# A linear-attention and expert layer on eight cores: state rows, loads and the output stage in another order

## The diff under test

- `stage_DE`: the eight state rows of a main chunk are issued right behind the output matmuls, ahead of the norm's Ln and Exp and of the Wo matmuls, where they stood behind them. In the prefix they use three PSUM banks where they used six. Row 0 waits for all eight diagonals of a chunk, where each row waited for its own.
- `stage_A_blk`: the load of the next tokens in the prefix waits for the end of the projections, as the squares do; it waited for nothing but the load before.
- The extra buffers s_w4 and s_w5 go; the first quarters of Wv and Wg come through the ring.
- `stage_G` is issued right behind the experts, where it stood in the middle of the next stage's B.
- The factor 1/16 moves from the eviction of q into the bias of an Exp; s_eb has one copy where it had two; some small buffers move.

```diff
-    def stage_A_blk(x_src, t0, blk, cpar, load_w, sq_w=()):
+    def stage_A_blk(x_src, t0, blk, cpar, ext_w):
...
-        g_dma(bsl[:, :, :], _rearr(rows), wait=[(gx, gx.n)] + list(load_w), sem=gx)
+        g_dma(bsl[:, :, :], _rearr(rows), wait=[(gx, gx.n)] + list(ext_w), sem=gx)
...
-    def stage_DE(prefix, tpms, qbm=None, kbm=None, epar=0):
+    def stage_DE(prefix, tpms, qbm=None, kbm=None):
...
-            def state_rows(c=c):
-                nonlocal scpy, dgv
-                for r in range(NKC):
-                    rr = rot2p if (prefix and r % 2 == 1) else rot2
-                    pS, w2 = rr.next()
-                    mm(pS[:, :], s_diag[:, r, :], s_S[:, r, :], start=True,
-                       stop=False, wait=w2 + [dgv[r]])
...
-            if prefix:
-                state_rows()
+            for r in range(NKC):
+                pS, w2 = rot2.next()
+                mm(pS[:, :], s_diag[:, r, :], s_S[:, r, :], start=True, stop=False,
+                   wait=w2 + ([(ve, dgv)] if r == 0 else []))
...
+            scpy = (sc, sc.n)
+            if c + 1 < NCH:
+                dgv = diag_build(c + 1)
             if not prefix:
                 s_op(lambda e: e.activation(
                     out=s_gsc[:, 84:88], in_=s_gsc[:, 80:84],
...
                 f1m = (ve, ve.n)
-                state_rows()
...
-        sqw = [(ve, ve.n)]
+        demark = [(te, te.n), (ve, ve.n)]
...
-        blks = [stage_A_blk(nsrc, nt0, b, ncp, (), sq_w=sqw)
-                for b in range(NBLK)]
+        blks = [stage_A_blk(nsrc, nt0, b, ncp, demark) for b in range(NBLK)]
         xnm = stage_A_xpose(blks, (te, te.n))
-        if st == cfg.NPST - 1:
-            g_dma(s_w4[:, :, :], _rearr(Wv[:, 0:512]),
-                  wait=[(ve, ve.n), (sc, sc.n), (te, te.n)], sem=gs4)
-            g_dma(s_w5[:, :, :], _rearr(Wg[:, 0:512]),
-                  wait=[(tg[0], tg[0].n), (te, te.n)], sem=gs5)
-            wu_pref[0] = ((s_w4, (gs4, gs4.n)), (s_w5, (gs5, gs5.n)))
-        stage_DE(True, tpms, epar=cpar)
+        stage_DE(True, tpms)
...
-        if wu_pref[0] is not None:
-            dedv = wu_pref[0]
-            wu_pref[0] = None
-            pv = pg2 = None
-        else:
-            dedv = (None, None)
-            pv = wu_next(Wv[:, 0:512])
-            pg2 = wu_next(Wg[:, 0:512])
+        pv = wu_next(Wv[:, 0:512])
+        pg2 = wu_next(Wg[:, 0:512])
...
-        pend_G[0] = (t0, cpar)
-    emit_pend_G()
+        stage_G(t0, cpar)
```

More of the change, by code:

```diff
@@ L182, in build @@
                   at=big0 + attn_sz + DV * 2 + 2048)
-    s_diag = alloc("s_diag", [128, NKC, 128], BF16, at=jb_off + 4096)
-    s_wgk2 = alloc("s_wgk2", [16, NKC, 128], BF16, at=jb_off + 2048)
+    s_diag = alloc("s_diag", [128, NKC, 128], BF16, at=jb_off + 2048 + 1024)
+    s_wgk2 = alloc("s_wgk2", [16, NKC, 128], BF16, at=jb_off + 2048 + 1024)
     wslot = [alloc(f"s_w{i}", [128, 4096], BF16) for i in range(4)]
@@ L202, in build @@
     s_xntm = alloc("s_xntm", [128, 2, 4, D], BF16, at=offs["s_kd"])
-    s_w4 = alloc("s_w4", [128, NDC, 512], BF16, at=offs["s_qg"])
-    s_w5 = alloc("s_w5", [128, NDC, 512], BF16, at=offs["s_kd"])
     s_hfm = alloc("s_hfm", [128, NDC, ST], BF16, at=si0)
@@ L210, in build @@
     s_jf = alloc("s_jf", [128, 1024], F32, at=si0 + 16384 + 8192 + 4096)
-    s_eb = alloc("s_eb", [128, 2, NKC, NCH], F32)
+    s_eb = alloc("s_eb", [128, NKC, NCH], F32)
     s_cols = alloc("s_cols", [128, 2, 8, NTC], F32)
@@ L227, in build @@
     c_os = alloc("c_os", [128, 128], F32)
-    c_or1 = alloc("c_or1", [1, 128], BF16)
+    c_or1 = alloc("c_or1", [1, 512], BF16)
     s_gateb = alloc("s_gateb", [1, NE], BF16)
@@ L257, in build @@
     pl = mksem("pl")
-    gs4 = mksem("gs4")
-    gs5 = mksem("gs5")
     xd = mksem("xd")
@@ L336, in build @@
     rot2 = Rot([pc_, pd, pf2[:, 512:1024]])
-    rot2p = Rot([pf1[:, 0:512], pf1[:, 512:1024], pf2[:, 0:512]])
     g_dma(c_idf[:, :], identf)
@@ L344, in build @@
     g_dma(s_rms[:, :], rms_c)
-    g_dma(c_or1[0:1, :], onesrow[0:1, 0:128])
+    g_dma(c_or1[0:1, :], onesrow)
     g_dma(s_gateb[:, :], gatebr)
@@ L365, in stage_A_blk @@
                 wait=[(gx, gw), (gd, cm)] +
-                     (([(tg[par], tg[par].n)] + list(sq_w)) if i == 0 else []))
+                     (([(tg[par], tg[par].n)] + list(ext_w)) if i == 0 else []))
             v_op(lambda e, b=bsl, q=q, i=i, tc=tc: e.reduce_sum(
@@ L412, in stage_A_xpose, with stage_A @@
         return xnm
-    def stage_A(x_src, t0, cpar):
-        blks = [stage_A_blk(x_src, t0, blk, cpar, ()) for blk in range(NBLK)]
+    def stage_A(x_src, t0, cpar, ext_w=()):
+        blks = [stage_A_blk(x_src, t0, blk, cpar, ext_w) for blk in range(NBLK)]
         return stage_A_xpose(blks, None)
@@ L434, in load_B_smalls, with stage_B @@
         return gd.n
-    def stage_B(gw, gate, xnm, epar=0, stop=None, mid=None,
-                pf2g=False):
+    def stage_B(gw, gate, xnm, stop=None):
         if stop == "Bs":
@@ L445, in stage_B @@
                        start=(dc == 0), stop=False,
-                       wait=([(gd, gw), xnm[tc // 4]] +
-                             ([(sc, sc.n)] if (tc == 0 and pf2g) else []))
-                       if dc == 0 else [])
+                       wait=[(gd, gw), xnm[tc // 4]] if dc == 0 else [])
                 mm(pf2[:, tc * 4:(tc + 1) * 4], ones1, s_gateb[:, :],
@@ L537, in stage_B @@
             wfm_pending[0] = (ve, ve.n)
-        if mid is not None:
-            mid()
         eqms = []
@@ L561, in stage_B @@
             s_op(lambda e, hf=hf: e.activation(
-                out=s_eb[:, epar, hf * 4:(hf + 1) * 4, :],
+                out=s_eb[:, hf * 4:(hf + 1) * 4, :],
                 in_=s_bb[:, hf * 4:(hf + 1) * 4, 127::128],
@@ L567, in stage_B @@
                 out=s_Eq[:, hf * 4:(hf + 1) * 4, :], in_=s_bb[:, hf * 4:(hf + 1) * 4, :],
-                func=ACT.Exp, scale=1.0 / GN))
+                func=ACT.Exp, scale=1.0 / GN, bias=s_cv[:, 1:2]))
             eqms.append((sc, sc.n))
@@ L571, in stage_B, with proj_fm @@
         return eqms, emms
-    def proj_fm(dst, Wd, gate_sb, eq_marks, jb_ok=None, evscale=None):
+    def proj_fm(dst, Wd, gate_sb, eq_marks, jb_ok=None):
         first = True
@@ L604, in proj_fm @@
                 s_op(lambda e, ps=ps, jb=jb: e.activation(
-                    out=jb, in_=ps[:, :], func=ACT.Identity,
-                    scale=1.0 if evscale is None else evscale),
+                    out=jb, in_=ps[:, :], func=ACT.Identity),
                     wait=[(te, te.n)] + ew + firstjb +
@@ L618, in proj_fm, with proj_tm @@
         return bmarks
-    def proj_tm(dst, Wd, act, vm, pre_slot=None, ev_w=(), ded=None):
+    def proj_tm(dst, Wd, act, vm, pre_slot=None, ev_w=()):
         first = True
@@ L623, in proj_tm @@
         for q4 in range(4):
-            if q4 == 0 and ded is not None:
-                wview, gwait = ded
-                slot = None
-            else:
[L628 to L631, removed]
+            slot = pre_slot if (q4 == 0 and pre_slot is not None) \
+                else wu_next(Wd[:, q4 * 512:(q4 + 1) * 512])
+            gw = gsl[slot].n
             for tc in range(NTC):
@@ L635, in proj_tm @@
                     mm(ps[:, :], s_xn[:, dc, tc * 128:(tc + 1) * 128],
-                       wview[:, dc, :],
+                       slotv(slot, NDC, 512)[:, dc, :],
                        start=(dc == 0), stop=(dc == NDC - 1),
-                       wait=(w0 + [gwait] +
+                       wait=(w0 + [(gsl[slot], gw)] +
                              ([vm] if first else [])) if dc == 0 else [],
@@ L649, in proj_tm, with stage_C @@
                         out=dst[:, tc, q4 * 512:(q4 + 1) * 512], in_=ps[:, :],
-                        func=act), wait=[(te, te.n)] + evw)
-                    evw = []
+                        func=act), wait=[(te, te.n)])
                     rot.done(sc)
[L653 to L657, removed]
+            wu_done(slot)
+    def stage_C(prefix, eq_marks, em_marks, pre=(None, None)):
         vm = (te, te.n)
-        proj_tm(s_v, Wv_p if prefix else Wv, None, vm, pre_slot=pre[0],
-                ded=ded[0])
+        proj_tm(s_v, Wv_p if prefix else Wv, None, vm, pre_slot=pre[0])
         if not prefix:
             proj_tm(s_silu, Wg, ACT.Silu, vm, pre_slot=pre[1],
-                    ev_w=g_marks[0], ded=ded[1])
+                    ev_w=g_marks[0])
         qbm = None
         if not prefix:
-            qbm = proj_fm(s_qg, Wq, s_Eq, eq_marks, jb_ok=eq_marks[1],
-                          evscale=1.0 / 16.0)
+            qbm = proj_fm(s_qg, Wq, s_Eq, eq_marks, jb_ok=eq_marks[1])
         kbm = proj_fm(s_kd, Wk_p if prefix else Wk, s_Em, em_marks,
@@ L676, in stage_C @@
                     in0=s_kd[:, kc, c * 128:(c + 1) * 128],
-                    scalar1=s_eb[:, epar, kc, c:c + 1], scalar2=None,
-                    op0=ALU.mult),
+                    scalar1=s_eb[:, kc, c:c + 1], scalar2=None, op0=ALU.mult),
```

(59 more changed lines are left out.)

## What the kernel has to compute

```python
xn = _layernorm(x)
# attention
q, k, v = x @ Wq, x @ Wk, x @ Wv
g = log_sigmoid(x @ Wgk1 @ Wgk2 + bgk2) / 16
# per chunk, bb = cumsum(g)
qg = qb * exp(bb) * scale;  kd = kb * exp(-bb)
A = where(mask, qg @ kd.T, 0)
o = A @ vb + qg @ S
S = S * exp(b_last)[..., None] + (kb * exp(b_last - bb)).T @ vb
o = o * rsqrt(mean(o * o) + EPS) * rms_w
o = (o * silu(x @ Wg)) @ Wo
# experts: h = relu(LN(xn @ w1 + b1)); out = LN(h @ w2 + b2), top-2 softmax weights
x = x + attention(xn) + experts(xn)
```

## The kernel as it stood

| | us |
|---|---|
| time, median of 3 runs | 2700.13 |
| time of the profiled execution | 2698.79 |
| its span on the slowest core (cores 2677.2 to 2697.2) | 2697.2 |
| TensorE busy (matmul) | 1534.0 (57%) |
| VectorE busy | 951.7 (35%) |
| ScalarE busy | 880.0 (33%) |
| mean granted TensorE clock on that core | 0.792 of full |

### Profiler output for the unedited kernel

The page is one execution under the profiler, slowest core; times in us unless marked ns, Lnnn a source line. Parts: engine busy times, 40 slices in busy tenths (PEclk is TensorE's granted clock), DMA queues, the critical chain, the costliest instruction groups (busy, mean ns, idle before and its releaser), DMA issues.

```text
span 2697.2 us, 25538 instructions; the slowest of 8 cores (2677.2 to 2697.2 us)
## 1 busy us (share of the span) xinstructions
PE 1534.0 (57%) x6272; PEld 581.5 (22%) x6272; DVE 951.7 (35%) x2139; ACT 880.0 (33%) x1617; POOL 106.9 (4%) x152
## 2 busy tenths in 40 slices
PE   1291539244698066559596562199236556966850
PEld 0040104111243022213132220044112112322210
DVE  2432433253402334333335352421233341154253
ACT  1410732164234123215353333313313213533531
POOL 1000000000000000000000000000000001000000
PEclk9696759676799588869897785599668878977975
DMA  8041233144144210145364743034310106455213
GB/s 129 0 79 28 36 48 63 24 71 64 17 63 69 41 24 16 24 63 87 68 108 67 119 70 106 19 48 68 62 28 17 24 9 96 76 85 85 49 33 124
DMA packets 258285, 155.32 MB, mean 58 GB/s; under 512 B 173016, under 2 KB 242648, under 8 KB 258144
## 3 DMA queue, kind: packets, MB, share of 16 engines
q0 software_dynamic: 84576, 94.96, 22.9%
q1 hardware_dynamic: 168960, 41.96, 8.9%
q10 hardware_dynamic: 4608, 16.78, 1.8%
HBM read 198.04 MB, written 8.39 MB: 77 GB/s over the span
## 4 chain that ended last, share of the span: by engine, by line
PE 50%; DVE 21%; DMA 11%; issue 8%; ACT 7%; DVEq 2%; SPq 1%; ACTq 0%; POOL 0%; POOLq 0%
PE pa L291 21%; PE pb L291 19%; PE pf L291 8%; DVE s_bb L550 4%; DMA s_kgT<-s_kgs 4%; DVE s_kgs L674 3%; DMA s_gx<-x_tm 2%; DMA s_ogf<-s_ogc 2%; ACT s_sg L474 2%; DVEq L64 2%; DVE s_z L942 1%; DVE s_z L948 1%; DMA s_w<-W 1%; SPq L406 1%; ACT s_bb L543 1%
## 5 line engine op out<-in xcount | busy, mean ns | idle before, releaser
L291 PE MATMUL pa<-s_w,s_xn 128*128 128x512 bf16 x1280 | 329.7, 404 | 380.7 <-DVE s_v L643 240.1
L291 PE MATMUL pb<-s_w,s_xn 128*128 128x512 bf16 x1280 | 313.3, 389 | 4.8 <-DMA s_w<-W 4.8
L291 PEld LDWEIGHTS pa<-s_w,s_xn 128*128 128x128 bf16 x1280 | 124.6, 102 | 550.2 <-issue 428.5
L291 PE MATMUL pf<-s_w,s_ogf 128*128 128x512 bf16 x512 | 142.1, 447 | 130.9 <-DMA s_ogf<-s_ogc 130.9
L291 PE MATMUL pa<-s_w,s_hfm 128*128 128x512 bf16 x512 | 128.1, 395 | 73.7 <-DMA s_hfm<-s_h 63.8
L291 PEld LDWEIGHTS pb<-s_w,s_xn 128*128 128x128 bf16 x1280 | 122.8, 100 | 165.7 <-issue 37.4
L550 DVE TENSOR_TENSOR_SCAN s_bb<-c_os,s_bb 128x128 f32<-128x128 f32 x256 | 108.8, 425 | 108.8 <-ACT s_bb L543 82.9
L862 DVE TENSOR_TENSOR s_mcol<-s_scol 128x8 f32<-128x8 f32 x16 | 2.7, 167 | 405.2 <-ACT s_jb L922 404.6
L674 DVE TENSOR_SCALAR s_kgs<-s_kd,s_eb 128x128 bf16<-128x128 bf16 x256 | 65.3, 255 | 169.0 <-DMA s_kgT<-s_kgs 110.3
L291 PE MATMUL pb<-s_w,s_hfm 128*128 128x512 bf16 x512 | 122.7, 383 | 0.0
L291 PE MATMUL pa<-s_v,s_AT 128*128 128x512 bf16 x32 | 13.3, 415 | 166.8 <-DVE s_AT L749 160.9
(11 more groups left out here) (176 smaller groups left out, 2195.8 us busy)
## 6 DMA issues: line engine op xcount, KB each, us to landing
s_w<-W POOLq DMA_DIRECT2D x32, 1024.0 KB, 12.8
s_w<-Wv_p POOLq DMA_DIRECT2D x8, 1024.0 KB, 19.7
s_w<-Wv POOLq DMA_DIRECT2D x8, 1024.0 KB, 16.9
s_w<-Wg POOLq DMA_DIRECT2D x8, 1024.0 KB, 10.7
s_w<-Wo POOLq DMA_DIRECT2D x8, 1024.0 KB, 11.9
s_gx<-x_tm ACTq DMA_DIRECT2D x16, 512.0 KB, 4.1
out<-s_jf ACTq DMA_DIRECT2D x16, 512.0 KB, 2.9
s_xt<-xp_tm POOLq DMA_DIRECT2D x4, 1024.0 KB, 11.5
```

The source lines that it names most:

```text
L291: ret = e.matmul(out=o, lhsT=l, rhs=r, start=st, stop=sp)
```

## On the chip

The kernel now needs 3.3% more time.

| | before | after |
|---|---|---|
| time, median | 2699.83 us (10 runs) | 2794.65 us (9 runs) |
| ratio | | 1.0334, 95% interval 1.0294 to 1.0373 |
| span of the profiled execution, slowest core | 2697.2 us | 2792.1 us |
| TensorE busy | 1534.0 us | 1547.7 us |
| VectorE busy / ScalarE busy | 951.7 / 880.0 us | 951.5 / 880.8 us |

What follows compares the result with a forecast made beforehand. No single engine was taken to set the pace, but a serial chain through ScalarE, VectorE and transposing DMAs. The terms summed as 2700 + 24 + 22 + 4 - 3 = 2747 us; the forecast was 2748 us, range 2722 to 2780.

Steps and rivals of the forecast that it cites:

- the rows': Main recurrence: eight state rows ahead of the norm add 5.5 us, about 4.0 come back; +1.5 us per chunk, +24 us.
- the banks': Prefix: rows on three banks go at 0.69 us instead of about 0.66, plus the wait for all eight diagonals; +4 us.
- the ring's: Last expert phase: fetching the first Wv and Wg quarters through the ring still falls into it; 0 us.
- The loads of the next tokens become exposed in the prefix: Prefix: next tokens' loads, 8.0 to 14.2 us to landing, become exposed; 11 us per stage, two stages, +22 us.
- The output stage ahead of the gates: Output stage moved ahead of the gates: its 52.6 us stay serial, only the last store, 2.6 us, gets covered; -3 us.
- a way to a shorter time: Main recurrence: if ScalarE's evictions overlapped with the wait for the transposes, the rows would cost nothing; near 2720 us.

## Looking back

### Why the prediction failed

The forecast was 2748 us in a range of 2722 to 2780; it came to 2794.65. The direction was right, and every part that was named as slower is slower. Two terms were mis-sized, the rows' and the banks', and one was taken as zero, the ring's.

**The main cause of the outcome is the eight state evictions that ScalarE now does ahead of the norm in each main chunk.** Moving the rows alone, in the kernel before, cost 41 us (ratio 1.0152) of the 94.8. In the kernel after, putting Ln, Exp and the scaling back ahead of the rows, with TensorE's order as changed, gave back 115 us (to 2679 us): the evictions then fall into the wait for the transposes. Fetching Wg's first quarter ahead of its turn cost 21 us more (ratio 1.0078 alone), and the late prefix loads 22 us (ratio 1.0081 alone).

1. *The rows delay Ln by 5.5 us per chunk and give 4.0 us back: +1.5 us, 16 times, +24 us.* The mechanism was right, the size was not: 41 us with the rows alone moved. The sum treated TensorE as if it ran at the same clock before and after. In the stretch from the first Wo to the last, the granted clock fell, and the same number of matmuls took 7.6 us more in the first main stage (124.45 against 116.81 us) and 5.1 us more in the second (123.21 against 118.11). The windows of the first main stage's recurrence in the kernel before (columns: stretch, its length, busy time and number of instructions of PE, PEld, DVE, ACT and POOL, granted clock, DMA share, GB/s):

```profile
948.30:1141.45 193.15, 116.81 (x477) 43.73 (x478) 72.17 (x175) 57.17 (x126) 0.00 (x0) 0.86 0.11 20
```

the same of the kernel after:

```profile
998.19:1209.27 211.08, 124.45 (x477) 45.34 (x478) 70.13 (x167) 57.18 (x126) 0.00 (x0) 0.82 0.09 18
```

of the kernel before with the rows alone moved (between the transposes that open the first and the last chunk, one matmul less):

```profile
947.05:1159.33 212.28, 125.44 (x476) 45.56 (x476) 70.07 (x168) 57.19 (x126) 0.00 (x0) 0.81 0.09 18
```

and of the kernel after with the norm put ahead of the rows:

```profile
994.68:1154.93 160.25, 112.69 (x477) 42.23 (x478) 70.69 (x170) 57.16 (x126) 0.00 (x0) 0.93 0.13 23
```

   The same work at a granted clock of 0.86, 0.82, 0.81 and 0.93. The slow matmuls sit on the chain, in two places. The first is the start of Wo: the run at 1119.56, behind 7.48 us of idling, has a granted clock of 0.50, the lower of the clock's two levels (1.2 GHz), in its first seven matmuls and 0.99 in the rest. In two windows of the kernel after, same columns:

```profile
1119.56:1122.07 2.51, 2.51 (x7) 0.86 (x8) 0.00 (x0) 0.00 (x0) 0.00 (x0) 0.50 0.52 100
1122.07:1127.50 5.43, 5.43 (x26) 2.48 (x25) 0.00 (x0) 0.00 (x0) 0.00 (x0) 0.99 0.00 0
```

   The Trainium skill says in "TensorE: Matmul & The Clock Gate", Part 1, that the default state is throttled and that activity releases the throttle; the trace agrees, with 0.50 behind the idling and 0.99 later in the same run of matmuls. The second place is the outputs, behind 2.79 us of idling for the masks. In some chunks they start at the lower level:

```profile
1071.77 0.59 PE L287 MATMUL pa<-s_v,s_AT 128*128 128x512 bf16 x1 [2.79 <-DVE s_AT L724]
1072.15 1.06 PE L287 MATMUL pa<-s_S,s_qg 128*128 128x512 bf16 x2
```

   The two s_S matmuls take 1.06 us here and 0.59 us at full clock (1143.69 with the norm first). In others the clock falls only in the middle of the outputs, behind the same 2.79 us (at 1133.07, for the outputs that start at 1131.14), so this wait alone does not tell when it falls.

   How much of the 17 us between 24 and 41 is the clock, no run took apart, but the traces do. Over 14 chunks (the first seven intervals from one Wo run to the next in each main stage), with the rows alone moved against the kernel before, a chunk takes 2.64 us more on average, and 16 times that is 42 us:

   - the evictions stand 5.5 us ahead of Ln, as forecast;
   - from the end of Wo to the outputs it is 3.2 us instead of 7.2, so 3.9 us come back, as forecast;
   - the Wo run, a chunk's 32 Wo matmuls, takes 9.5 us instead of 8.8: +0.6 us;
   - ScalarE's squares for the norm end late, 6.4 us behind the start of the outputs instead of 5.3, in 8 chunks of the 14, where it was 2: +0.5 us on average.

   At one and the same clock the forecast of 24 us would have been about right. The last two items are the same matmuls at a lower granted clock, 1.1 us per chunk, 17 to 18 us over 16 chunks. Why the clock is lower with the rows ahead of the norm stays open. The wait ahead of Wo stayed (7.5 us, where it was 7.9), and the wait for the masks grew from 1.94 to 2.79 us; but it is 2.79 us with the norm first too, at a granted clock of 0.93.

2. *Fetching the first Wv and Wg quarters through the ring costs nothing, because they are read during the last expert phase.* This was the step that failed outright. TensorE does not wait for the first quarters; what was not followed is the next use of their slots. The ring hands out slots 0, 1, 2, 3 in turn. Wv's first quarter takes 0, Wg's first takes 1, Wv's second, third and fourth take 2, 3 and 0, and Wg's second wants slot 1, where Wg's first quarter waits unused through all of Wv. It can be issued only when that quarter is used up, and TensorE waits one full load: 11.63 us ahead of the matmul at 809.68, and again in the second main stage (a 10.47 us load at 1872.71 in the chain). With the ring alone put into the kernel before, TensorE waited 21.3 us for Wg in two waits, and the time rose by 21 us. With Wg's first quarter fetched in its turn, in the kernel after, the time fell to 2769.41 us from 2794.65.

3. *The loads of the next tokens become exposed in the prefix, 11 us in each of two stages: +22 us.* Right. The load wait alone cost 22 us. In the first prefix stage the first diagonal starts at 302.16 where it started at 291.15; in the second it loses 11.8 us more. One load of about 10.7 us is exposed per stage, and the second hides behind the first block's work.

4. *Rows on three PSUM banks go at a pitch of 0.69 us instead of 0.66, and the first waits for all eight diagonals: +4 us over both prefix stages.* It was about twice that, and not by the pitch: ScalarE's evictions stand 0.69 us apart in both kernels. From the first diagonal to the next stage's small loads the first prefix stage took 49.1 us (302.16 to 351.25), where it took 45.0 (291.15 to 336.12): +4.1 us. The second took 49.7 (596.42 to 646.12), where it took 44.9 (569.53 to 614.44): +4.8 us. In the first stage 2.6 us of it are the wait for all eight diagonals: the first eviction starts 4.19 us behind the first diagonal (306.35), where it was 1.57 (292.72). About 2 us more are the banks: the next stage's loads wait for TensorE's last rows, which with six banks ran further ahead of ScalarE. The loads began 2.14 us ahead of the last eviction (335.06 and 337.20), and now 0.17 (350.20 and 350.37). This was read from the traces; it was not run by itself.

5. *The output stage ahead of the gates: -3 us.* Right: 2.7 us by the traces.

The parts add up to 41 + 21 + 22 by the runs, + 9 - 3 by the traces: 90 us, and the ratio of 1.0334 is 90 us on 2700 (79 to 101 by its interval). Against the 94.8 us between the medians about 5 us are left. The last output stage grew by 3.2 us of them with the same instructions, its loads taking longer: the eight in the chain took 35.6 us together, where they took 32.2. Why, no run shows.

The prediction also named a way to a shorter time: evictions that overlap with the wait for the transposes would cost nothing, near 2720 us. In this change that could not come about, since ScalarE took the evictions in the order in which they stood, ahead of Ln. With the order of the two turned it did, and more: the kernel took 2679 us. A chunk then takes 22.8 us, where it took 27.7 before the change and 30.1 after it. So rows between the outputs and Wo are a gain of 4.9 us per chunk, provided that the norm's Ln and Exp stand ahead of them; this is what the change missed.

### What to carry to other kernels

Before independent work is moved into another engine's waiting time, look at which in-order engine has to finish it: matmuls that fill TensorE's wait bring evictions with them, and those must be issued behind the step that the chain needs next (here Ln and Exp), not ahead of it. In a ring of weight slots, fetch in the order of use; a block fetched early holds its slot until its turn and stops the ring when that slot comes round, so early fetches need slots outside it. And when two orders are priced, leave room for the granted clock: here the order that filled most of TensorE's wait ahead of Wo was granted 0.93 and its matmuls were shorter; the order that kept that wait was granted 0.81, and its longer matmuls cost 1.1 us per chunk.

### What the runs showed of the hardware that was not expected

- The same 477 matmuls of one recurrence (the first main stage's, from its first Wo to its last) took 116.81, 124.45 and 112.69 us in three orders, at a granted clock of 0.86, 0.82 and 0.93, with no matmul added or removed. With the norm first a whole Wo run of 32 matmuls took 7.07 us from its start at 1133.18 at a granted clock of 1.00, 1.01 us after the engine's last work; after the change it took 8.36 us behind 7.48 us of idling (1119.56), and up to 9.91 us elsewhere (1027.69 in the chain of waits).
- So a reordering gained more than its waits: 115 us, where eight evictions of 0.69 us in 16 chunks are 88 us. By the traces a chunk became 7.3 us shorter: 5.5 us are the evictions and 1.8 us the Wo run, 7.6 us on average instead of 9.3.
